# Softmax arithmetic, value weighing, index preparation and row scatters rescheduled in a sampled-attention and expert kernel

**Profiler page.** How to read it: one execution, slowest core, us unless ns; L and a number is a source line. 1 busy time by engine, 2 the same in 40 slices (tenths; PEclk the granted TensorE clock), 3 DMA queues, 4 the chain that set the end, 5 groups by cost and what they waited for, 6 DMA issues and landing times.

```text
span 968.9 us, 13701 instructions
## 1 busy us (share of the span) xinstructions
PE 636.3 (66%) x3898; PEld 398.0 (41%) x3927; DVE 622.3 (64%) x1579; ACT 421.9 (44%) x906; POOL 380.1 (39%) x345
## 2 busy tenths in 40 slices
PE   4496896586758554499954727687752212999991
PEld 2242343243323241398922313343422112787881
DVE  2768998968949889378724624786855666333343
ACT  2483875676648533255621313343531010444442
POOL 2314224373272188400056884456230001556641
PEclk9797897987788857699965858897995555999996
DMA  5695884553647003255425111000020000111115
GB/s 152 236 302 155 300 286 157 194 190 112 207 158 256 7 34 124 73 162 143 138 61 218 31 30 30 6 12 1 11 75 34 0 1 8 42 42 39 44 33 141
DMA packets 82752, 102.82 MB, mean 106 GB/s; under 512 B 11317, under 2 KB 66169, under 8 KB 82298
## 3 DMA queue, kind: packets, MB, share of 16 engines
q1 hardware_dynamic: 58618, 80.04, 25.4%
q0 software_dynamic: 6592, 13.51, 4.7%
q10 hardware_dynamic: 17472, 8.39, 3.0%
HBM read 82.25 MB, written 19.66 MB: 105 GB/s over the span
## 4 chain that ended last, share of the span: by engine, by line
PE 36%; DVE 31%; ACT 8%; issue 7%; POOL 6%; DMA 6%; another core or an unknown queue 3%; SPq 2%; ACTq 0%; DVEq 0%; POOLq 0%
POOL xs L586 4%; DMA oh<-index 4%; PE PS L1983 4%; DVE oh L1177 3%; PE PS L1961 3%; PE PS L1966 3%; DVE nmx L1314 2%; PE PS L1892 2%; PE PS L1974 2%; PE PS L1791 2%; PE PS L1698 2%; PE PS L1864 2%; POOL yb L618 1%; DVE pk L1190 1%
## 5 line engine op out<-in xcount | busy, mean ns | idle before, releaser
L618 POOL DMA_INDIRECT yb<-ys,yrow x64 | 61.7, 964 | 114.8 <-DMA ys<-y 92.7
L586 POOL DMA_INDIRECT xs<-xn,row x64 | 78.4, 1224 | 32.2 <-issue 18.6
L1177 DVE TENSOR_SCALAR oh<-oh,pcol 128x2048 bf16<-128x2048 bf16 x80 | 72.3, 904 | 25.4 <-DMA oh<-index 24.4
L1693 PE MATMUL PS<-oh,T 128*128 128x512 bf16 x211 | 67.3, 425 | 26.0 <-ACT oh L779 21.8
L581 POOL TENSOR_TENSOR vv<-vv,coef 128x1280 f32<-128x1280 f32 x16 | 44.7, 2794 | 96.5 <-DVE coef L1161 96.2
L684 POOL DMA_INDIRECT xg<-xrows,tok x39 | 37.6, 963 | 107.7 <-DVE tok L1523 96.1
L1698 PE MATMUL PS<-oh,T 128*32 128x512 bf16 x960 | 76.4, 422 | 1.3 <-issue 1.0
L1707 PE MATMUL PS<-ident,gs 128*128 128x128 f32 x320 | 58.5, 311 | 26.7 <-ACT vv L800 26.7
L1314 DVE TENSOR_REDUCE nmx<-PS 128x4 f32<-128x616 f32 x64 | 48.9, 793 | 27.0 <-remote 19.0
L1707 PEld LDWEIGHTS PS<-ident,gs 128*128 128x128 f32 x320 | 37.8, 154 | 65.2 <-issue 52.3
L778 ACT ACTIVATE oh<-oh,pcol 128x512 bf16<-128x512 bf16 x80 | 57.7, 722 | 14.8 <-DMA oh<-index 14.8
(11 more groups left out here) (370 smaller groups left out, 1728.9 us busy)
## 6 DMA issues: line engine op xcount, KB each, us to landing
oh<-index SPq DMA_DIRECT2D x80, 512.0 KB
oh<-index SPq DMA_DIRECT2D x80, 128.0 KB
x<-xs SPq DMA_DIRECT2D x96, 64.0 KB, 2.0
ys<-y ACTq DMA_DIRECT2D x48, 128.0 KB, 2.3
w0r<-in_w SPq DMA_DIRECT2D x8, 384.0 KB, 5.5
xs<-nil SPq DMA_DIRECT2D x8, 256.0 KB
wg1r<-in_wg SPq DMA_DIRECT2D x1, 2048.0 KB
wu1r<-in_wu SPq DMA_DIRECT2D x1, 2048.0 KB
```

Source lines behind the costliest of these rows:

```text
L586: pool.indirect_dma_start(xs[:], bass.IndirectOffsetOnAxis(ap=row0[:, QT * b + t, k:k + 1], axis=0), xn1[:, b % 2, t, :], None).then_inc(s ...
L618: pool.indirect_dma_start(yb[:, b % 2, t, k, :], None, ys[:], bass.IndirectOffsetOnAxis(ap=yrow0[:, QT * b + t, k:k + 1], axis=0))\
L1177: dve.tensor_scalar(main, main, pcol[:, 0:1], None, ALU.is_equal).then_inc(s["oh_main"], 1)
L1693: pe.matmul(o, T2[:, b % 2, p, n // NK, :], oh[:, slot, GH, :], start=(p == 0), stop=False, skip_group_check=True)
```

**Starting point.**

| what | value |
|---|---|
| time, median of 3 runs | 974.22 us (971.43 to 975.37) |
| time of the profiled execution | 970.68 us |
| its span in the profile | 968.9 us |
| busy over the span: PE, DVE, ACT, POOL | 66%, 64%, 44%, 39% |
| shares of the chain that ended last: PE, DVE, ACT, POOL, DMA | 36%, 31%, 8%, 6%, 6% |
| most of that chain by line | POOL scatter L586 4%, DMA of the index rows 4%, DVE one-hot L1177 3% |
| one-hots on DVE (L1177) | 80, mean 904 ns |
| value weighing on POOL (L581) | 16, mean 2794 ns |
| row scatters on POOL (L586) | 64, mean 1224 ns |

**Task.**

```python
# first layer: 16 heads of 8 features, 5 sampled points for each query
loc_x = mod(ref + off + loc, length)
ix = ((loc_x / (key_len - 1) * 2 - 1 + 1) * key_len - 1) / 2
x0 = floor(ix); dx = ix - x0; i0 = x0; i1 = i0 + 1
sk = 0.5 * ((1 - dx) * K[i0] + dx * K[i1])     # zero outside the keys
sv = 0.5 * ((1 - dx) * V[i0] + dx * V[i1])
attn = softmax(sum(Q / sqrt(8) * sk), over the 5 points)
ctx = sum(attn * sv, over the 5 points)
x = x + ctx @ Wo.T + bo
# second layer: each token goes to 4 of 32 experts
scores = sigmoid(norm(x) @ gate_w.T); ids = top4(scores + e_bias)
```

**Patch.**

- Of the softmax, the scores before the maximum, the subtraction of the maximum and the two products that give the weights go from DVE to GpSimd; the maximum, the sum and the reciprocal stay on DVE. Each handover has a semaphore of its own. The exponential stands one step later, `combine` two steps later.
- GpSimd weighs the values in two halves, in two steps, each after a wait for that step's one-hot on DVE.
- The index of the next batch is finished in prep step 9, where it was 13.
- The slots behind a batch start at 11 instead of 9, and the scatters go one to a step instead of four.
- Semaphore names of later norms are shared to make room (not shown); their order is the same.

```diff
@@ -39,8 +39,9 @@
 PREP_SLOTS = 17
 OH_LEAD = 2
 SCATTER_FIRST = 24
-POST_SLOTS = {9: [9], 10: [10], 11: [11], 12: [13], 13: [14], 14: [15], 15: [16], 16: [17], 17: [19], 18: [20], 19: [21, 22],
-              20: [23], 21: [24], 22: [25], 23: [26], 24: [27]}
+POST_SLOTS = {11: [9], 12: [10], 13: [11], 14: [13], 15: [14], 16: [15], 17: [16], 18: [17], 19: [19], 20: [20], 21: [21, 22],
+              22: [23]}
+POST_SLOTS.update({SCATTER_FIRST - 1 + n: [SCATTER_FIRST + n] for n in range(16)})
 POST_LAST = max(POST_SLOTS)
 HIGH_FIRST, HIGH_PIECES, LOW_PIECES = 44, 8, 4
 SLOTS_OH = 5
@@ -51,7 +52,8 @@
 FIRST_BANKS = {"tab1": 0, "xnT": 3, "qT": 4, "off": 7, "tab0": 2, "qhg": 1, "dxT": 4}
 FIRST_PE = ("tab1", 3, 4, 6, "tab0", 8, 15)
 FIRST_ACT = (1, 2, 3, 4, 6)
-FIRST_DVE = (0, 2, 5, "tab1", 7, 10, 11, 12, 13, "tab0", 15, 9, 16)
+FIRST_DVE = (0, 2, 5, "tab1", 7, "turns", "wrap", "place", "floor", "tab0", 15, 9, 16)
+DVE_PREPS = {7: (7, "turns"), 8: ("wrap", "place"), 9: ("floor", 9)}
 FIRST_POOL = (0, "tab1", "tab0", 3)
 POST_USES = ("ctxT", "y", "xnT", "lg", "rank")
 T0 = K0 * TOKENS // P + E0
...
@@ -573,26 +575,57 @@
                         pool.tensor_tensor(tt[:, 2, ch], tabr, tt[:, 1, ch], ALU.subtract).then_inc(s["tab_ready"], 1)
                         pool.wait_ge(s["tab_ready"], 2 * b + i + 1)
 
-            def weigh_values(q):
+            def raw_scores(q):
+                d = dxg[:, (q // NG) % 2, q % NG]
+                if q:
+                    pool.wait_ge(s["sc_in"], q)
+                pool.wait_ge(s["pkr_ready"], q + 1)
+                c.link(pool.tensor_tensor(sc[:], pkr[:, :, 1, :], d, ALU.mult))
+                pool.tensor_tensor(sc[:], sc[:], pkr[:, :, 0, :], ALU.add).then_inc(s["sc_raw"], 1)
+
+            def lower_scores(q):
+                pool.wait_ge(s["peak_ready"], q + 1)
+                pool.tensor_tensor(sc[:], sc[:], sm[:, 0, :].unsqueeze(1).to_broadcast([P, NK, QT * GH]), ALU.subtract)\
+                    .then_inc(s["sc_in"], 1)
+
+            def weights(q):
+                d = dxg[:, (q // NG) % 2, q % NG]
+                w = coef[:, q % 2].rearrange("p q k s -> p k s q")
+                pool.wait_ge(s["share_ready"], q + 1)
+                if q >= 2:
+                    pool.wait_ge(s["vw_ready"], 2 * (q - 1))
+                c.link(pool.tensor_tensor(w[:, :, 0, :], ee[:], sm[:, 2, :].unsqueeze(1).to_broadcast([P, NK, QT * GH]), ALU.mult))
+                pool.tensor_tensor(w[:, :, 1, :], w[:, :, 0, :], d, ALU.mult).then_inc(s["coef_ready"], 1)
+
+            def weigh_values(q, half, g):
                 pool.wait_ge(s["coef_ready"], q + 1)
                 pool.wait_ge(s["vv_used"], NK * (q + 1))
-                w = coef[:, q % 2].rearrange("p q k s -> p q (k s)").unsqueeze(2).to_broadcast([P, QT * GH, HD, NK * 2])
-                v = vv[:, q % 3].rearrange("p q c k s -> p q c (k s)")
+                pool.wait_ge(s["oh_main"], min(g + OH_LEAD + 1, ALL_STEPS))
+                mine = slice(half * QT * GH // 2, (half + 1) * QT * GH // 2)
+                w = coef[:, q % 2, mine].rearrange("p q k s -> p q (k s)").unsqueeze(2).to_broadcast([P, QT * GH // 2, HD, NK * 2])
+                v = vv[:, q % 3, mine].rearrange("p q c k s -> p q c (k s)")
                 pool.tensor_tensor(v, v, w, ALU.mult).then_inc(s["vw_ready"], 1)
 
-            def scatter_rows(b, t):
+            def scatter_rows(b, n):
+                t, k = divmod(n, K0)
                 pool.wait_ge(s["rows_made"], b + 1)
-                for k in range(K0):
-                    pool.indirect_dma_start(xs[:], bass.IndirectOffsetOnAxis(ap=row0[:, QT * b + t, k:k + 1], axis=0),
-                                            xn1[:, b % 2, t, :], None).then_inc(s["scattered%d" % (b % 2)], 16)
+                pool.indirect_dma_start(xs[:], bass.IndirectOffsetOnAxis(ap=row0[:, QT * b + t, k:k + 1], axis=0),
+                                        xn1[:, b % 2, t, :], None).then_inc(s["scattered%d" % (b % 2)], 16)
 
             for n in FIRST_POOL:
                 prep(0, n)
             for g in steps():
-                if (g - 6) % NK == 0 and g >= 11 and g < ALL_STEPS + 6:
-                    weigh_values((g - 6) // NK - 1)
-                if g == ALL_STEPS + 1:
-                    weigh_values(B * NG - 1)
+                q, k = divmod(g - 2, NK)
+                if k == 0 and 1 <= q <= B * NG:
+                    lower_scores(q - 1)
+                if k == 2 and 1 <= q <= B * NG:
+                    weights(q - 1)
+                if k == 3 and 1 <= q <= B * NG:
+                    weigh_values(q - 1, 0, g)
+                if k == 4 and 1 <= q <= B * NG:
+                    weigh_values(q - 1, 1, g)
+                if k == 4 and 0 <= q < B * NG:
+                    raw_scores(q)
                 preps, posts = parts(g)
                 for b, n in preps:
                     prep(b, n)
@@ -798,7 +831,7 @@
                     act.wait_ge(s["pt_used"], m + 1)
                     pt = PS[:, PT_BANK[m % 2], :].rearrange("p (q v s c) -> p v s q c", q=QT * GH, v=2, s=2)
                     act.copy(vv[:, q % 3, :, :, k, :], pt[:, 1].rearrange("p s q c -> p q c s")).then_inc(s["vv_used"], 1)
-                if g > NK and g % NK == 2 and g < ALL_STEPS + NK:
+                if g > NK and g % NK == 3 and g < ALL_STEPS + NK:
                     q = g // NK - 1
                     act.wait_ge(s["sc_in"], q + 1)
                     act.activation(ee[:], sc[:], ACT.Exp, scale=0.5 * INV_SQRT).then_inc(s["sc_exp"], 1)
...
@@ -1035,16 +1068,16 @@
                 if n == 7:
                     dve.wait_ge(s["prep_read"], prep_use(b, "off") + 1)
                     c.link(dve.scalar_tensor_tensor(out=v0[:], in0=v0[:], scalar=pcol[0:HK, 2:3], in1=locrow[:], op0=ALU.add, op1=ALU.add))
-                if n == 10:
+                if n == "turns":
                     c.link(dve.tensor_scalar(vi[:], v0[:], rlength, None, ALU.mult))
                     c.link(dve.scalar_tensor_tensor(out=v0[:], in0=vi[:], scalar=minus_length, in1=v0[:], op0=ALU.mult, op1=ALU.add))
-                if n == 11:
+                if n == "wrap":
                     c.link(dve.tensor_scalar(v1[:], v0[:], rlength, 0.0, ALU.mult, ALU.is_lt))
                     c.link(dve.scalar_tensor_tensor(out=v0[:], in0=v1[:], scalar=length, in1=v0[:], op0=ALU.mult, op1=ALU.add))
-                if n == 12:
+                if n == "place":
                     c.link(dve.tensor_scalar(v0[:], v0[:], float(M) / (M - 1), -0.5, ALU.mult, ALU.add))
                     c.link(dve.tensor_copy(vi[:], v0[:]))
-                if n == 13:
+                if n == "floor":
                     c.link(dve.tensor_tensor(dxf[:], vi[:], v0[:], ALU.is_gt))
                     c.link(dve.tensor_tensor(v1[:], vi[:], dxf[:], ALU.subtract))
                     if b:
@@ -1141,28 +1174,18 @@
                 return dve.reduce_sum(pkr[:, points].rearrange("p k s q -> p (k s q)"),
                                       pk[:, points].rearrange("p k s q c -> p (k s q) c"), AX_X)
 
-            def weigh(q):
-                d = dxg[:, (q // NG) % 2, q % NG]
-                c.link(dve.tensor_tensor(sc[:], pkr[:, :, 1, :], d, ALU.mult))
-                c.link(dve.tensor_tensor(sc[:], sc[:], pkr[:, :, 0, :], ALU.add))
-                c.link(dve.reduce_max(sm[:, 0, :], sc[:].rearrange("p k q -> p q k"), AX_X))
-                dve.tensor_tensor(sc[:], sc[:], sm[:, 0, :].unsqueeze(1).to_broadcast([P, NK, QT * GH]), ALU.subtract)\
-                   .then_inc(s["sc_in"], 1)
-
-            def weights(q):
-                d = dxg[:, (q // NG) % 2, q % NG]
+            def peak(q):
+                dve.wait_ge(s["sc_raw"], q + 1)
+                dve.reduce_max(sm[:, 0, :], sc[:].rearrange("p k q -> p q k"), AX_X).then_inc(s["peak_ready"], 1)
+
+            def share(q):
                 dve.wait_ge(s["sc_exp"], q + 1)
-                w = coef[:, q % 2].rearrange("p q k s -> p k s q")
                 c.link(dve.reduce_sum(sm[:, 1, :], ee[:].rearrange("p k q -> p q k"), AX_X))
-                c.link(dve.reciprocal(sm[:, 2, :], sm[:, 1, :]))
-                if q >= 2:
-                    dve.wait_ge(s["vw_ready"], q - 1)
-                c.link(dve.tensor_tensor(w[:, :, 0, :], ee[:], sm[:, 2, :].unsqueeze(1).to_broadcast([P, NK, QT * GH]), ALU.mult))
-                dve.tensor_tensor(w[:, :, 1, :], w[:, :, 0, :], d, ALU.mult).then_inc(s["coef_ready"], 1)
+                dve.reciprocal(sm[:, 2, :], sm[:, 1, :]).then_inc(s["share_ready"], 1)
 
             def combine(q):
                 b, g = divmod(q, NG)
-                dve.wait_ge(s["vw_ready"], q + 1)
+                dve.wait_ge(s["vw_ready"], 2 * (q + 1))
                 if g == 0 and b:
                     dve.wait_ge(s["post_ps"], post_use(b - 1, "ctxT") + 1)
                 dve.reduce_sum(ctok[:, :, g * GH * HD:(g + 1) * GH * HD],
@@ -1185,24 +1208,27 @@
                 q, k = divmod(m, NK)
```

(37 more changed lines are left out.)

**Effect.** Run time went down by 4.5%.

The changed kernel takes 933.56 us (median of 10 runs, 925.64 to 941.71) against 974.75 us (10 runs, 971.28 to 980.85): the ratio is 0.955, 95% interval 0.951 to 0.959. That is 41 us by the medians and 44 us by the ratio (0.045 x 974). One of the ten runs, at 941.71 us, counts as slow: the median has it, the ratio leaves it out. Its profiled execution took 926.67 us, with a span of 924.9 us, against 968.9 us.

A forecast was written before the change was run, and what follows sets the result against it. Between 60 and 342 us VectorE was taken as nearest to a bound, busy 231 of 282 us, the rest waiting in order. 974 - 15 - 9 - 5 + 4 = 949 us, range 930 to 966 us.

The forecast's parts named there:

- work taken off VectorE: Sampling, 60 to 342 us: five elementwise operations of each of 16 groups leave VectorE, 24 us of work, counted as 15 us gained.
- the earlier index: Next batch's index comes four steps earlier; the 5.0 us chain wait for its rows, three times, should vanish: 9 us gained.
- fewer collisions and spread scatters: Halves placed behind a one-hot (2.58 us when meeting other work, against 0.75) and scatters one to a step: 5 us gained.
- a longer tail: After the last sample, softmax handovers and scatters in GpSimd's queue delay the weighing and the last scatters: 4 us lost.
- the rival: 80 small GpSimd operations collide with one-hots; if half do, 72 us on VectorE, about 985 us; slower by over 0.5%: 0.07.

**Why the prediction was right in sign and range, and where it was off.**

Forecast was 949 us, as 974 less 15 for work taken off VectorE, 9 for the earlier index, 5 for fewer collisions and spread scatters, and plus 4 for a longer tail. Measured was 933.56 us. The term of 5 us was far too small, and it held what the kernel gained most by. The earlier index was counted as a gain by itself, which it is not.

**The main cause is that the scatters no longer stand in a row in GpSimd's queue.** It is the largest single part of the gain. With only the scatters spread out, the old kernel took 0.984 of its time (947.71 against 967.32 us): 16 us of 44. With only the scatters put back to four in a step, the changed kernel took 0.989 of the time before: 33 us of the 44 us gone. These 33 us are more than the kernel before paid. Up to the end of the last scatter they were 30.8 us in the profiled executions, and 11.1 of them arose because, with the later slots, a row of scatters came ahead of the last weighing, 24.1 us behind the last sample instead of 12.8 us; before the change the row stood behind the weighing. Without them the row is still the largest part, some 22 us by the ratio, but the weighing in halves, at 13 us and 17.4 us in the profile, comes near it. The forecast put the spread under collisions, and these it made worse: the mean one-hot went from 904 to 972 ns in the old kernel.

**How the row cost the old kernel its time is only in part known.** GpSimd's queue was held for some 22 us by 16 scatters, but in all of sampling no compute engine waited for what stood behind them. What the trace shows is ScalarE, VectorE and SyncE standing for 11.6, 7.4 and 19.0 us, partly at the same time, with no releaser in the trace, while or just after GpSimd worked through a row. With the scatters spread these waits were 0, 0.7 and 3.9 us. So the spread removes them, and what makes them stays open.

**Moved to GpSimd, the softmax makes the row dearer.** Here the queue itself is the cause: two operations of 0.36 and 0.35 us behind eight scatters held VectorE for 11.71 us, and the two longest gaps between samples were 15.06 and 12.98 us. In sampling, the row cost 19.7 us with the softmax on GpSimd and 7.8 us with it on VectorE. So moving the softmax without spreading the scatters gains nothing that can be measured: with the row in both, it is 0.989 (0.982 to 0.996) with the move and 0.982 (0.974 to 0.990) without, and the last scatter ends at 383.4 and 384.5 us.

**Work off VectorE: forecast 15 us, measured 8 us, and 13 us in the profile.** With the arithmetic put back alone, the kernel took 0.963 of the time before instead of 0.955, with intervals that touch; up to the last scatter it lost 13.3 us. The forecast of 15 us is not refuted. The fear that small operations on GpSimd would stretch the one-hots enough to make the kernel slower was right in kind and small in size: the one-hots were 63 ns longer than with the arithmetic on VectorE, 5 us on 80, where the rival counted 72 us.

**The halves: part of the 5 us, measured 13 us.** With one whole weighing operation and no wait, the mean one-hot went from 857 to 1008 ns, 12.1 us on 80, and the kernel took 0.969; up to the last scatter it lost 17.4 us. The forecast had the right mechanism (2.58 us against 0.75) and did not multiply it out: the mean of 904 ns before against 0.75 us on 80 one-hots was already 12 us.

**The earlier index: forecast 9 us, measured 6 us when undone, and nothing by itself.** Undone alone, the ratio was 0.961 (intervals that touch), and 9.1 us were lost up to the last scatter; done alone on the old kernel, it was 0.998 (0.994 to 1.003). The wait on the chain was real, and the three waits in SyncE's queue, 39.9 us in all, went. But the same arithmetic on the fullest engine, moved from steps 10 to 13 into steps 7 to 9, came ahead of the samples there: in the third batch they lost 3.4 us, and 3.6 us more in step 14, against 9.0 us gained between. The forecast took the wait off the chain and put nothing for the work that moved. Why the early index is worth something only with the rest of the change is not shown.

**The tail: forecast plus 4 us, measured plus 2.9 us** (from the last sample to the end of the last scatter 60.9 us before, 63.8 us after). The way to the end of the weighing grew by 5.3 us, and quicker scatters, by 2.4 us, took part of that back. This held.

The four parts undone one by one cost 33, 13, 8 and 6 us, 60 together for a gain of 41 to 44 us: they are not terms of a sum. That the time fell inside the range, at its lower end, is in part luck: the two parts put at 5 us together measured several times that, and the range was wide enough because the parts overlap. What was not tried: the halves alone and the softmax alone on the old kernel, and, by themselves, the two later starting slots behind a batch and the later `combine`, which the other parts need.

**What to carry to other kernels.**

Long runs of operations that nobody waits for soon (stores, scatters) belong between the short ones that others wait for, one at a time. Count how long the run holds its queue, and look what stands behind it: here 22 us ahead of the softmax's small steps, and ahead of the last operation of the stage. Do so before moving more handovers into that queue, since here each made the row dearer. A long run can cost time even where the trace shows nobody waiting for its queue, as in the kernel before; only trying the spread alone showed it. A wait on the chain just before a busy engine can be worth less than its length, because the work that ends it must be done by someone; moving that work within the same engine gained nothing here. Undoing a part of a change measures it among the other parts, and can show a cost that the kernel before never had, so try the part alone on the old kernel too.

**What the runs showed of the hardware.**

- A one-hot on VectorE (128x2048 bf16) that meets a 2.72 us multiplication on GpSimd does not slow down in part: it ends 0.57 us after the other ends, and takes 2.52 us instead of 0.75 us. Small multiplications of 128x80 take 0.35 us on GpSimd undisturbed, and 0.55 and 0.57 us in the mean of the 16 of each of two lines.
- A scatter of 128 rows holds GpSimd for 0.96 us at the least, with 0.30 us between two; 16 in a row took some 22 us.
- In the kernel before, no engine but GpSimd, which issued scatters, did anything from 278 to 281.7 us; ScalarE stood for 7.1 us with nothing in the trace to wait for, and two samples lie 9.34 us apart. ScalarE and SyncE both wait there, in the program, for the signal that TensorE gives with the last multiplication of a step. The last one on record ends at 277.8 us, and both go on at 281.75 us. The old kernel with the early index alone shows such waits too (a gap of 8.54 us; ScalarE 16.3 us in three), and so does the changed kernel with row and softmax undone (9.5 us in three). The old kernel with spread scatters (a gap of 0.99 us) and the changed kernel (1.39 us) have none on ScalarE. Of the five kernels with spread scatters one has such a wait on ScalarE, of 2.3 us. Whether the signal came late or TensorE still worked without a record, the trace doesn't show; what holds the engines there was not tested and stays open.
